# Stores of a tile issued by ScalarE in place of SyncE, in a spectral and gradient kernel

## Chip, cores and metric

One Trainium2 chip, one of its cores. The metric is the time of one execution in device microseconds; where several runs are compared, their median.

## What is computed

The input is x of 8 images, 512 x 512 pixels, 32 channels in 16 groups of two, in float32. Cut to what matters:

```python
# _gn: normalisation over (rows, columns, 2 channels) of each group
# layer 0: spectral convolution of the 32 x 32 lowest modes
xf = rfft2(_gn(x)); low = xf[:, :32, :32, :]
y = irfft2(pad(einsum('bxyc,xycd->bxyd', low, W)))
x = x + y
# layer 1: magnitude of the gradient of the normalised sum
p = _avg_pool3_same(_gn(x))
x = x + sqrt(sobel_x(p)**2 + sobel_y(p)**2 + 1e-6)
```

## The kernel before, in words

There are three passes. The forward pass reads all of x once and makes the low modes and the statistics (up to about 900 us). The modes pass mixes the channels of the modes. The gradient pass, from about 975 us to the end, is where the change lies: it reads x again, adds the inverse transform y, makes the gradient and writes the output.

The gradient pass goes through 16 turns (an image and one half of its channels each). A turn has 9 tiles of two blocks of rows, `TILES`; a tile has 8 steps, `HG`, one for each group of two channels (g = 0 to 7; g = 6 is the seventh). A last, short turn treats the bottom strips of all images. A tile of x lies in `xb`, which has three slots; tile k uses slot k % 3. The result is written over x in the same slot, then stored, and then the tile k + 3 is loaded there.

In each step, for step number s:

- TensorE makes y of step s (`yps`, line 935), in some steps a column of the next turn's transform (`spread`, `mps`, line 913), in the seventh step the ghost columns of the next tile (line 968, the first reader of a newly loaded tile), then the second half of the gradient of step s - 3 and the first half of step s - 2 (`gps`, line 994; each half is four matmuls of the high part `phi` and four of the low part `plo`, and twice as many in the first tile of a turn).
- VectorE adds the squares of s - 4 (line 1166), adds y to x (line 1149), makes the low part of s - 1 (line 1157) and writes the result of s - 5 (line 1176).
- ScalarE makes the high part of s - 1 (`phi`, line 1080), the square root of s - 5 (`mag`, line 1098), the squares of s - 3 out of PSUM (`sq`, line 1088), in some steps a copy of `g_t` (line 1052) or `aside` (line 1062), and in the seventh step the ghost columns (line 1071).

The lags are `LAG_HI, LAG_LO, LAG_FIRST, LAG_SECOND, LAG_SQ, LAG_SUM, LAG_MAG, LAG_OUT = 1, 1, 2, 3, 3, 4, 5, 5`. So the last result of a tile is written in the fifth step of the next tile (g = 4). `gps` has two buffers: the first half of step s waits until the square of step s - 2 has been read out (line 1007). Each engine works off its own list in the written order, and semaphores link the lists. SyncE waits for the last result of tile k, stores it (four DMAs of 448 KB, and four small ones more in the first tile of a turn, lines 808 and 810), waits until these stores have landed, and loads tile k + 3 (eight DMAs of 256 KB, line 778). GpSimd fetches the modes of the next turn and puts rows of y aside for the strips. `alone(engine, passed)` is an increment of a semaphore that carries a further wait.

Of the kernel before, what the change touches and what calls it, by code (L numbers as in the profile page):

```python
# [49 lines left out]
CH = C // CG  # L50
HG = GROUPS // CG
PH = 4
ROWS = P // PH
UP = W // PH
UG = UP + 2
SPAN = UG * GROUP
RB = 2
VALID = ROWS - 4
# [5 lines left out]
STEPS = TILES * HG  # L64
XSLOTS = 3
# [120 lines left out]
def need(engine, semaphore, count):  # L186

    if not (isinstance(count, int) and count <= 0):
        engine.wait_ge(semaphore, count)


def alone(engine, passed):


    engine.sem_inc(passed, 1)
# [452 lines left out]
def gradient_pass(nc, sb, ps, sem, x, out, od, strip_y, ew_hi, ew_lo, eh_t, hmat, ghost_t, mean1,  # L648
# [5 lines left out]
    LAG_HI, LAG_LO, LAG_FIRST, LAG_SECOND, LAG_SQ, LAG_SUM, LAG_MAG, LAG_OUT = 1, 1, 2, 3, 3, 4, 5, 5  # L654
# [3 lines left out]
    with ExitStack() as gr:  # L658
        xb = sb("xb", [P, XSLOTS, RB, UG, CH], at=gr)
# [15 lines left out]
        x_out = [sem(f"x_out{i}") for i in range(XSLOTS)]  # L675
# [3 lines left out]
        mag_done, out_done = sem("mag_done"), sem("out_done")  # L679
# [5 lines left out]
        passed = sem("gradient_passed")  # L685
# [36 lines left out]
        def spread_channel(s):  # L722

            number = s.tile * 2 + s.g // 4
            return number if s.g % 4 == 0 and s.tile < TILES - 1 and not (isinstance(s.turn, int) and s.turn >= TURNS - 1) else None
# [12 lines left out]
        def g_channel(parity, c):  # L738

            return g_t[:, parity, c // GROUP, :, :, c % GROUP]  # L740
# [22 lines left out]
        def stores(n, k):  # L763

            each = 16 * PH * (TILES // XSLOTS)
            if k % XSLOTS == 0:
                return n * (each + 16 * PH) + 16 * PH * (k // XSLOTS + 2)
            return n * each + 16 * PH * (k // XSLOTS + 1)

        with nc.Block() as block:  # L770
            @block.sync
            def _(sp):

                def load(n, k):
                    for r in range(RB):
                        row = (RB * k + r) * VALID
                        for e in range(PH):
                            sp.dma_start(xb[e * ROWS:(e + 1) * ROWS, k % XSLOTS, r, 1:1 + UP, :],  # L778
                                         x[n, row:row + ROWS, e, :].rearrange("h (u c) -> h u c", c=CH)
                                         ).then_inc(x_in[k % XSLOTS], 16)  # L780

                def of_strip(b, e, first=0):
                    at = e * ROWS + b % (B // RB) * STRIP
                    return slice(at + first, at + STRIP), b // (B // RB)

                def load_strip(cg):
                    for b in range(B):
                        for e in range(PH):
                            rows, r = of_strip(b, e)
                            sp.dma_start(xb[rows, cg, r, 1:1 + UP, :],  # L790
                                         x[cg * B + b, STRIP0:, e, :].rearrange("h (u c) -> h u c", c=CH)
                                         ).then_inc(x_in[cg], 16)

                def load_strip_y(cg):

                    sp.wait_ge(y_done, (TURNS - 1) * STEPS)
                    sp.wait_ge(strip_done, (TURNS - 1) * HG)
                    sp.wait_ge(strip_out, 16 * PH * (HG // 2) * B * (cg + 1))
                    for r in range(RB):
                        sp.dma_start(strip_ys[:, cg, r].rearrange("p g v -> p (g v)"),  # L800
                                     strip_y[cg * RB + r].rearrange("e b h g v -> (e b h) (g v)")).then_inc(strip_in, 16)

                def store(n, k):
                    slot, row = k % XSLOTS, RB * k * VALID + 2
                    for e in range(PH):
                        first = e * ROWS + 2
                        dst = out[n, row:row + RB * VALID, e, :].rearrange("(r h) (u c) -> h r u c", r=RB, c=CH)
                        sp.dma_start(dst, xb[first:first + VALID, slot, :, 1:1 + UP, :]).then_inc(x_out[slot], 16)  # L808
                        if k == 0:
                            sp.dma_start(out[n, 0:2, e, :].rearrange("h (u c) -> h u c", c=CH),  # L810
                                         xb[e * ROWS:e * ROWS + 2, slot, 0, 1:1 + UP, :]).then_inc(x_out[slot], 16)

                def turn(n, last=False):
                    for k in range(TILES):

                        sp.wait_ge(out_done, n * STEPS + (k + 1) * HG)
                        store(n, k)
                        if last and k in (0, TILES - 1):
                            load_strip_y(1 if k else 0)
                        after = k + XSLOTS  # L820
                        if last and after >= TILES + CG:
                            continue

                        sp.wait_ge(x_out[k % XSLOTS], stores(n, k))
                        if last and after >= TILES:
                            load_strip(after - TILES)
                        else:
                            load(n + after // TILES, after % TILES)

                for half in range(2):  # L830
                    for part in range(2):
                        for twice in range(2):
                            sp.dma_start(first_modes[half * SIDE:(half + 1) * SIDE, :, part, twice].bitcast(F32),  # L833
                                         od[0].rearrange("(t r) (c v) -> t r c v", t=2, c=C)[part, :, 0:CH]
                                         ).then_inc(first_staged, 16)
                for k in range(XSLOTS):
                    load(0, k)
                with sp.Fori(0, TURNS - 1) as n:
                    turn(n)
                turn(TURNS - 1, last=True)  # L840
                for cg in range(CG):
                    sp.wait_ge(out_done, TURNS * STEPS + (cg + 1) * HG)
                    for b in range(B):
                        for e in range(PH):
                            rows, r = of_strip(b, e, 2)
                            sp.dma_start(out[cg * B + b, STRIP0 + 2:, e, :].rearrange("h (u c) -> h u c", c=CH),
                                         xb[rows, cg, r, 1:1 + UP, :]).then_inc(x_out[cg], 16)
                for slot in range(XSLOTS):
                    sp.wait_ge(x_out[slot], stores(TURNS - 1, TILES - XSLOTS + slot) + (16 * B * PH if slot < CG else 0))
# [195 lines left out]
            def _(act):  # L1045
                A = nc.scalar

                def keep_g(m, parity, c, src):

                    act.wait_ge(g_ps, 2 * (m * CH + c + 1))  # L1050
                    alone(act, passed)
                    A.activation(g_channel(parity, c), src[:, :, 0:HALF_G], ACT.Copy).then_inc(g_done, 1)  # L1052
# [21 lines left out]
                def high_x(s):  # L1074
                    if not s.exists:
                        return
                    act.wait_ge(x1_done, s.number + 1)

                    need(act, grad_done, 2 * (s.number + 1 - PARTS))
                    A.activation(wide(phi[:, s.three]), x_of(s), ACT.Copy).then_inc(hi_done, 1)  # L1080

                def squares(s):
                    if not s.exists:
                        return
                    act.wait_ge(grad_done, 2 * (s.number + 1))

                    need(act, sum_done, s.number - 1)
                    A.activation(sq[:, s.two], gps[s.two][:], ACT.Square).then_inc(sq_done, 1)  # L1088
# [20 lines left out]
                for c in range(CH):  # L1109
                    keep_g(0, 0, c, banks[c % len(banks)])  # L1110
                ghost_columns(Step(0, 0, 0, 0))

                def turn(n, parity):
                    def emit(s, lagged):
                        high_x(lagged(LAG_HI))
                        magnitude(lagged(LAG_MAG))
                        squares(lagged(LAG_SQ))
                        c = spread_channel(s)
                        if c is not None:
                            keep_g(n + 1, 1 - parity, c, mps)  # L1120
                        put_aside(s)
                        ghost_columns(next_tile(s))
                    steps(n, parity, emit)
# [97 lines left out]
```

## Time and profile before

| | us |
|---|---|
| median of 3 runs | 4731.84 |
| lowest and highest run | 4731.21, 4737.86 |
| the profiled execution | 4694.97 |
| its span | 4693.4 |
| TensorE busy in it | 4122.4 |
| ScalarE busy in it | 3137.7 |

The profile is of one execution. PE is TensorE, PEld its weight loads, DVE VectorE, ACT ScalarE, POOL GpSimd, SPq the queue of SyncE, which issues DMAs. Times in the timeline are microseconds from the start of the span, and a merged row goes from the first start to the last end of its instructions. DMA issues are not counted as busy time. "issue" is time in which an engine waited for nothing that the profile shows.

### The profile page before, as it was taken

How to read it: one execution, taken by the hardware profiler on the slowest of the kernel's cores; microseconds unless marked ns; L12 is line 12 of the kernel's file. 1: busy time of each engine (PE TensorE's matmuls, PEld its weight loads, DVE VectorE, ACT ScalarE, POOL GpSimd, SP SyncE). 2: the span in 40 equal slices, each digit the busy share in tenths (PEclk: the TensorE clock that was granted, in tenths of full speed). 3: DMA queues.
4: the chain of work that ended last, by engine and by line, in shares of the span. 5: the costliest groups of instructions: out<-in, count | busy, mean ns of one | idle time of the engine just before them, and what ended most of it. 6: DMA issues, size and time to landing. Idle time of an engine off the chain costs nothing.

```text
span 4693.4 us, 136611 instructions
## 1 busy us (share of the span) xinstructions
PE 4122.4 (88%) x48474; PEld 2563.2 (55%) x48474; DVE 3815.7 (81%) x5959; ACT 3137.7 (67%) x4490; POOL 549.0 (12%) x1025
## 2 busy tenths in 40 slices
PE   5899886369999989999998999899989998999984
PEld 2334333246666665656565666566656665666553
DVE  5999996558888878878887889788978897888874
ACT  1222223448887877877787878787878887887764
POOL 2000000011111111111111111111111111111000
PEclk9999997579999999999999999999999999999997
DMA  9999993077777767776766767677767776777764
GB/s 296 389 379 381 384 388 125 1 185 172 168 175 169 173 153 164 165 172 152 170 165 154 173 159 177 146 170 163 182 153 173 171 181 161 167 171 167 181 133 100
DMA packets 203101, 893.06 MB, mean 190 GB/s; under 512 B 53425, under 2 KB 53874, under 8 KB 130738
## 3 DMA queue, kind: packets, MB, share of 16 engines
q1 hardware_dynamic: 177202, 859.92, 68.3%
q0 software_dynamic: 25216, 24.37, 2.4%
q8 instruction: 388, 6.36, 0.6%
q14 instruction: 295, 2.42, 0.2%
HBM read 603.03 MB, written 281.09 MB: 188 GB/s over the span
## 4 chain that ended last, share of the span: by engine, by line
PE 69%; issue 6%; DMA 1%; SPq 1%; ACT 0%; DVE 0%; POOL 0%; POOLq 0%; ACTq 0%; DVEq 0%
PE gps L994 50%; PE yps L935 15%; PE mps L913 3%; PE mps L935 1%; DMA strip_y<-aside 0%; DMA g_t<-strip_y 0%; DMA out_dram<-xb 0%; SPq L808 0%; ACT aside L1062 0%; PE mps L968 0%; DMA xb<-x_dram 0%; SPq L833 0%; DMA first_modes<-mixed_modes 0%; SPq L778 0%; POOL stage L873 0%
## 5 line engine op out<-in xcount | busy, mean ns | idle before, releaser
L994 PE MATMUL gps<-phi,hmat 64*128 64x512 f32 (+1 forms) x10368 | 1636.9, 400 | 20.8 <-issue 15.3
L1088 ACT ACTIVATE sq<-gps 128x1024 f32<-128x1024 f32 x1168 | 1199.6, 1027 | 556.6 <-PE gps L994 556.5
L994 PE MATMUL gps<-plo,hmat 64*128 64x512 f32 (+1 forms) x10368 | 1519.6, 375 | 31.4 <-issue 31.3
L994 PEld LDWEIGHTS gps<-phi,hmat 64*128 64x128 f32 x10368 | 869.6, 189 | 559.1 <-issue 464.1
L994 PEld LDWEIGHTS gps<-plo,hmat 64*128 64x128 f32 x10368 | 962.7, 189 | 220.1 <-issue 43.9
L1149 DVE TENSOR_TENSOR xb<-xb,yps 128x520 f32<-128x520 f32 x1152 | 798.0, 693 | 310.6 <-PE yps L935 310.0
L1166 DVE TENSOR_TENSOR ssum<-sq 128x512 f32<-128x512 f32 x1168 | 808.7, 692 | 294.7 <-ACT sq L1088 222.0
L1098 ACT ACTIVATE mag<-ssum,eps_t,gscale 128x512 f32<-128x512 f32 x1152 | 939.2, 815 | 0.0
L1176 DVE SCALAR_TENSOR_TENSOR xb<-xb,mean,mag 128x516 f32<-128x516 f32 x1152 | 865.2, 751 | 23.6 <-issue 23.2
L935 PE MATMUL yps<-g_t,eh_t 64*32 64x260 f32 x18432 | 809.4, 398 | 81.5 <-issue 80.3
L1157 DVE TENSOR_TENSOR plo<-xb,phi 128x520 fp32r<-128x520 f32 x1168 | 811.6, 695 | 23.1 <-ACT phi L1080 0.6
L1080 ACT ACTIVATE phi<-xb 128x520 fp32r<-128x520 f32 x1168 | 780.4, 668 | 15.8 <-issue 13.1
L340 DVE BATCH_NORM_STATS2 bn<-xa 128x6 f32<-128x512 f32 x1024 | 615.6, 678 | 92.4 <-DMA xa<-x_dram 89.3
L274 PE MATMUL zps<-xa,fh_t 128*64 128x512 f32 x2048 | 471.8, 603 | 86.4 <-DMA xa<-x_dram 82.3
L935 PEld LDWEIGHTS yps<-g_t,eh_t 64*32 64x32 f32 x18432 | 215.9, 105 | 451.2 <-issue 408.1
L314 ACT ACTIVATE zs<-zps 128x512 f32<-128x512 f32 x128 | 76.5, 598 | 516.8 <-PE zps L274 516.8
L274 PEld LDWEIGHTS zps<-xa,fh_t 128*64 128x64 f32 x2048 | 175.1, 138 | 369.0 <-issue 364.1
L873 POOL CAST stage<-raw 128x256 fp32r<-128x256 f32 x240 | 109.6, 457 | 1874.2 <-PE mps L913 1677.3
L1052 ACT ACTIVATE g_t<-mps 128x520 f32<-128x520 f32 x244 | 160.1, 656 | 230.5 <-PE mps L913 230.5
L865 POOL DMA_DIRECT2D raw<-mixed_modes x484 | 284.3, 592 | 194.9 <-POOL stage L873 191.0
L885 POOL DMA_DIRECT2D strip_y<-aside x256 | 129.3, 506 | 1038.9 <-ACT aside L1062 809.6
L913 PE MATMUL mps<-ew_lo,stage 64*128 64x260 f32 x960 | 136.7, 292 | 59.6 <-POOL stage L873 49.8
(105 smaller groups left out, 1418.4 us busy)
## 6 DMA issues: line engine op xcount, KB each, us to landing
xb<-x_dram SPq DMA_DIRECT2D x1152, 256.0 KB, 6.0
xa<-x_dram SPq DMA_DIRECT2D x128, 2048.0 KB, 14.1
out_dram<-xb SPq DMA_DIRECT2D x576, 448.0 KB
raw<-mixed_modes POOLq DMA_DIRECT2D x484, 32.0 KB, 5.1
mixed_modes<-split SPq DMA_DIRECT2D x8, 1024.0 KB
strip_y<-aside POOLq DMA_DIRECT2D x256, 16.2 KB, 5.6
g_t<-strip_y SPq DMA_DIRECT2D x4, 1040.0 KB, 12.7
wt<-w_dram POOLq DMA_DIRECT2D x32, 128.0 KB, 12.0
```

What stands on the lines that cost most here:

```text
L274: last = nc.tensor.matmul(zps[j % ZRING][h * RI:(h + 1) * RI], fh_t[:, t], xa[:, j % XRING, t, h * 512:(h + 1) * 512], start=(t == 0), sto ...
L340: last = nc.vector.bn_stats(bn[:, k, g, i], v[:, :, :, GROUP * g:GROUP * (g + 1)])
L865: pool.dma_start(raw[half * SIDE:(half + 1) * SIDE, c % STAGES], src.rearrange("r t d v -> r (t d) v")).then_inc(staged[c % STAGES], 16)
L935: last = T.matmul(dst[e * ROWS:(e + 1) * ROWS], eh_t[rows, cols], g_columns(rows, parity, g, e), start=True, stop=True)
L994: last = T.matmul(gps[s.two][:, d].rearrange("p (r v) -> p r v", r=RB)[:, blocks], hmat[rows, v, d, near], part[rows, s.three, blocks, u * ...
L1080: A.activation(wide(phi[:, s.three]), x_of(s), ACT.Copy).then_inc(hi_done, 1)
L1088: A.activation(sq[:, s.two], gps[s.two][:], ACT.Square).then_inc(sq_done, 1)
L1098: A.activation(mag[:, s.two, :, 0:UP * GROUP], ssum[:, s.two].rearrange("p (r v) -> p r v", r=RB), ACT.Sqrt, bias=eps_t[:], scale=gscale[: ...
L1149: V.tensor_tensor(x_of(s), x_of(s), wide(y), ALU.add).then_inc(x1_done, 1)
L1157: V.tensor_tensor(wide(plo[:, s.three]), x_of(s), wide(phi[:, s.three]).bitcast(F32), ALU.subtract).then_inc(lo_done, 1)
L1166: V.tensor_tensor(ssum[:, s.two], sq[:, s.two, 0], sq[:, s.two, 1], ALU.add).then_inc(sum_done, 1)
L1176: V.scalar_tensor_tensor(dst, dst, mean1[:, bass.ds(s.column, 1)], m.rearrange("p (u c) -> p u c", c=GROUP), ALU.add, ALU.add).then_inc(ou ...
```

## The change

SyncE no longer waits for the result and no longer issues the stores; it still waits for their landing and issues the loads. ScalarE gets `store`, with the wait for the result and the same DMAs, and calls it in the seventh step of the next tile, after the squares and ahead of the copies of that step. `done` is the step eight steps back, thus in the tile before.

```diff
                 def turn(n, last=False):
                     for k in range(TILES):
 
-                        sp.wait_ge(out_done, n * STEPS + (k + 1) * HG)
-                        store(n, k)
                         if last and k in (0, TILES - 1):
                             load_strip_y(1 if k else 0)
...
             def _(act):
                 A = nc.scalar
 
+                def store(n, k):
+                    act.wait_ge(out_done, n * STEPS + (k + 1) * HG)
+                    alone(act, passed)
+                    slot, row = k % XSLOTS, RB * k * VALID + 2
+                    for e in range(PH):
+                        first = e * ROWS + 2
+                        dst = out[n, row:row + RB * VALID, e, :].rearrange("(r h) (u c) -> h r u c", r=RB, c=CH)
+                        act.dma_start(dst, xb[first:first + VALID, slot, :, 1:1 + UP, :]).then_inc(x_out[slot], 16)
+                        if k == 0:
+                            act.dma_start(out[n, 0:2, e, :].rearrange("h (u c) -> h u c", c=CH),
+                                         xb[e * ROWS:e * ROWS + 2, slot, 0, 1:1 + UP, :]).then_inc(x_out[slot], 16)
...
                         squares(lagged(LAG_SQ))
+                        done = lagged(HG)
+                        if s.g == LAG_OUT + 1 and done.exists and not done.strip:
+                            store(done.turn, done.tile)
                         c = spread_channel(s)
```

The function `store` taken from SyncE is the same but for the engine and the wait, which stood in `turn`.

## Rows read from the trace of the kernel before

**Rows 1.** The page: span, busy time and share of each engine, chain by engine.

```profile
span 4693.4 us, 136611 instructions
...
PE 4122.4 (88%) x48474; PEld 2563.2 (55%) x48474; DVE 3815.7 (81%) x5959; ACT 3137.7 (67%) x4490; POOL 549.0 (12%) x1025
...
PE 69%; issue 6%; DMA 1%; SPq 1%; ACT 0%; DVE 0%; POOL 0%; POOLq 0%; ACTq 0%; DVEq 0%
```

**Rows 2.** Stretches, gradient pass: us, busy us by engine, granted clock, DMA share, GB/s.

```profile
1030.00:2030.00 1000.00, 945.88 (x12094) 618.90 (x12092) 850.19 (x1302) 806.66 (x1147) 152.57 (x285) 0.98 0.71 168
...
sum 3570.00, PE 3329.89 PEld 2176.79 DVE 2980.85 ACT 2825.62 POOL 512.79; mean PE 832.47 PEld 544.20 DVE 745.21 ACT 706.41 POOL 128.20
```

**Rows 3.** Waits of ScalarE in the gradient pass: us in total, times, longest.

```profile
ACT sq L1088 <- PE gps L994: 533.0, 770, 11.1
```

**Rows 4.** Line 808, SyncE's stores: ns min/median/max, first and last start.

```profile
L808 SPq DMA_DIRECT2D out_dram<-xb x576: 319/754/2814, 1031.5 to 4608.8; - x192
```

**Rows 5.** Timeline of SyncE's queue: start us, us from first start to last end.

```profile
2378.80 0.35 SPq L808 DMA_DIRECT2D out_dram<-xb  x1
...
2384.65 1.72 SPq L810 DMA_DIRECT2D out_dram<-xb  x1
...
2399.51 5.11 SPq L808 DMA_DIRECT2D out_dram<-xb  x4
2410.87 3.87 SPq L778 DMA_DIRECT2D xb<-x_dram  x8
2422.23 4.16 SPq L808 DMA_DIRECT2D out_dram<-xb  x4
```

**Rows 6.** Waits of SyncE in the gradient pass.

```profile
SPq L778 <- DMA out_dram<-xb: 844.7, 141, 7.6
```

**Rows 7.** Waits of TensorE in the gradient pass: its only one for a load.

```profile
PE mps L968 <- DMA xb<-x_dram: 0.4, 1, 0.4
```

**Rows 8.** Timeline of all engines, one tile's seventh step and after.

```profile
2404.64 1.03 ACT L1088 ACTIVATE sq<-gps 128x1024 f32<-128x1024 f32 x1 [0.66 <-PE gps L994]
...
2405.69 0.40 ACT L1071 ACTIVATE xb<-mps 64x32 f32<-64x32 f32 x2
...
2405.99 0.67 ACT L1080 ACTIVATE phi<-xb 128x520 fp32r<-128x520 f32 x1
...
2406.55 0.82 ACT L1098 ACTIVATE mag<-ssum,eps_t,gscale 128x512 f32<-128x512 f32 x1
...
2407.32 1.03 ACT L1088 ACTIVATE sq<-gps 128x1024 f32<-128x1024 f32 x1
...
2408.71 0.73 PE L994 MATMUL gps<-phi,hmat 64*128 64x512 f32 x4
...
2409.74 0.63 PE L994 MATMUL gps<-phi,hmat 64*128 64x512 f32 x4
...
2410.20 0.64 PE L994 MATMUL gps<-plo,hmat 64*128 64x512 f32 x4
...
2424.46 0.65 PE L935 MATMUL yps<-g_t,eh_t 64*32 64x260 f32 x9 [1.45 <-issue]
...
2425.03 0.73 PE L994 MATMUL gps<-phi,hmat 64*128 64x512 f32 x4
...
2427.58 0.24 PE L968 MATMUL mps<-xb,ghost_t 64*32 64x32 f32 x8
```

**Rows 9.** Timeline of TensorE after a gap of 3.52 us.

```profile
2323.83 0.40 PE L935 MATMUL mps<-g_t,eh_t 64*32 64x260 f32 x1 [3.52 <-issue]
...
2324.16 0.98 PE L994 MATMUL gps<-phi,hmat 64*128 64x512 f32 x4
...
2326.64 1.06 PE L994 MATMUL gps<-plo,hmat 64*128 64x512 f32 x4
```

**Rows 10.** Stretches: the slow matmuls after that gap, columns as in rows 2.

```profile
2324.00:2327.00 3.00, 3.00 (x15) 2.30 (x16) 0.00 (x0) 0.94 (x2) 0.00 (x0) 0.58 0.84 197
```

**Rows 11.** Line 778, the eight loads of one tile.

```profile
DMA to landing us min/median/max: 3.3/6.1/8.7
```

More of the change, by code:

```diff
@@ L801, in load_strip_y @@
                                      strip_y[cg * RB + r].rearrange("e b h g v -> (e b h) (g v)")).then_inc(strip_in, 16)
[L803 to L811, printed above, removed]
                 def turn(n, last=False):
                     for k in range(TILES):
-                        sp.wait_ge(out_done, n * STEPS + (k + 1) * HG)
-                        store(n, k)
                         if last and k in (0, TILES - 1):
```

## The prediction

> **What bounds the kernel now.** I read the page first. The span is 4693.4 us, TensorE is busy for 88% of it, and the chain that ended last is TensorE work for 69%, with no share worth naming for ScalarE or SyncE [rows 1]. The table of stretches shows the same for the gradient pass, in which all stores lie: of 1000 us TensorE is busy for 946, VectorE for 850, ScalarE for 807 [rows 2]. So TensorE sets the pace, but ScalarE has only some 190 us per 1000 to give away, and gives them in small pieces. Its list of waits names them: before a square it waits 770 times for the gradient matmuls, 533 us in all [rows 3], about 0.7 us each and 3.7 us per tile of eight steps (there are 143 tiles in that stretch). That is the size to hold against anything put on ScalarE.
>
> The first store is issued at 1031.5, the last at 4608.8 us [rows 4]; 143 tiles lie between, 25.0 us each on average. The tile that I follow below is one of the shorter ones: its stores start at 2399.51 and the next ones at 2422.23, 22.7 us later [rows 5].
>
> SyncE holds nobody back: it waits 844.7 us in all for stores to land before it loads [rows 6], and TensorE waits for a load once in the pass, for 0.4 us [rows 7].
>
> **The change part by part.**
>
> Taken from SyncE: the wait for the result and four stores a tile (eight at the first tile of a turn). Only the load was queued behind them, and that needs their landing anyway. Worth nothing, either way.
>
> Put on ScalarE: one wait and the stores. The wait is free: the result is there when the old stores start, at 2399.51, and ScalarE's square of the seventh step ends at 2404.64 + 1.03 = 2405.67 [rows 8]. The issues are not free. One store holds SyncE's queue for 319 ns at least, 754 in the median and 2814 at most [rows 4], and the four fill 5.11 us from the first start to the last end [rows 5]. The eight of a first tile run from 2378.80 to 2384.65 + 1.72 = 2386.37, 7.6 us [rows 5]. No row shows a store issued by ScalarE. The bounds are 4 x 0.32 = 1.3 us and 5.1 us; I take 5.1, since transfers, shapes and DMA engines are those of SyncE's row, and at that time no load is in flight from SyncE's queue that could have made its issues long.
>
> The Trainium skill speaks for the lower bound. "DMA: Bandwidth & Descriptors", section "Issuing engines are not separate DMA queues", says that issuing from several engines saves only the sequencer's time to start a DMA, usually small beside the transfer. By that the hold would be next to nothing and the sum that of the first rival below; the trace does not agree on "small" for these stores, with its 5.11 us [rows 5].
>
> Queued behind the stores on ScalarE are the ghost columns of the same step, and then the next step's high part (phi), square root and square. Today they run back to back, from the ghosts at 2405.69 to the start of the square at 2407.32, which ends at 2408.35 [rows 8]: 2.66 us. If the stores begin when the square before has ended, at 2405.67, they end at 2410.8 and the next square ends at 2413.4. If the sequencer issues while that square still runs, from 2404.64, it is 2412.4. TensorE's first half gradient writes the PSUM buffer that this square reads; it begins at 2409.74 [rows 8], so the slack today is 1.4 us. TensorE would thus stand from 2409.7 to between 2412.4 and 2413.4: 2.7 to 3.7 us a tile, and I take 3.2. VectorE's low part waits for phi, but phi is ready 1.7 us ahead of the square, and the ghosts are wanted a step later, so neither ends last. After that ScalarE needs 2.36 us from the start of phi to the end of the square [rows 8], against 2.68 us from one square to the next at TensorE's pace; it catches up, and the stall is paid once a tile.
>
> What the stall does to TensorE's clock. After an idle of 3.52 us four groups of matmuls run from 2324.16 to 2326.64 + 1.06 = 2327.70, 3.54 us [rows 9]; undisturbed they run from 2408.71 to 2410.20 + 0.64 = 2410.84, 2.13 us [rows 8]. The granted clock of the slow stretch is 0.58 of full speed [rows 10], that is, the lower level (1.2 GHz) for most of it. So 1.4 us are lost. After an idle of 1.45 us the next group takes 0.73 us as usual [rows 8], and nothing is lost. The stall forecast, 3.2 us, is nearer to the first: I add 1.3 us per tile, bounds 0 and 1.4.
>
> What is given back. TensorE's idle time in the pass is 3570 - 3330 = 240 us [rows 2], 1.7 us per tile, most of it "issue" (the profile shows nothing that TensorE waits for), in single gaps like that of 3.52 us. Some of these gaps would lie inside the new stall. I take off 0.7 us per tile, bounds 0 and 1.4.
>
> The load moves with the stores. It waits for their landing: the stores of 2399.51 are followed by the loads of 2410.87, 11.36 us on; the last of the eight is issued 3.6 us later (3.87 less 0.3) [rows 5], and the slowest landing of a tile is 8.7 us [rows 11]. Together 23.6 us from the first store to the new tile in place. The stores start at 2404.7 to 2405.7, so it would be in place at 2428.3 to 2429.3; TensorE reads it at 2427.58 [rows 8], 0.7 to 1.7 us too early. That is with the old period. With the stall and the slow stretch the read comes 4.5 us later, and the load is hidden again. Only the shortest tiles and the latest landings still wait; I count 15 us in all, bounds 0 and 50.
>
> The sum: 144 x (3.2 + 1.3 - 0.7) = 547 us. Eight issues hold ScalarE 2.5 us longer than four, partly inside slower periods; I count 1.9 us for each of 16 first tiles, 30 us. Late loads 15 us. In all 592 us. The profiled execution took 4695.0 us, 1.6 us more than its span, which gives 5287. The runs' median, 4731.84, is 37 us above that one execution; with the same sum it gives 5324, and I say 5320.
>
> **The rivals.**
>
> Cheap issue, late load. ScalarE issues each store in 0.32 us. The hold of 1.3 us is then inside the slack of 1.4, and TensorE does not stop for a square. But nothing lengthens the tile either, and the load comes late by the 0.7 to 1.7 us above in each short tile; long tiles have room. Taken over all intervals between TensorE's reads of the next tile, with the same 23.6 us and the stores 1.5 or 2.5 us behind the read, I get 184 or 277 us: 4916 to 5009. For it the minimum of 319 ns, against it the median.
>
> Half the hold. The four issues take 2.5 to 4 us and TensorE's stall stays too short to bring its clock down: 144 x 1 to 2.5 us, some loads late: 5010 to 5160.
>
> No change. Cheap issue, and landings quicker than 8.7 us because stores and loads are on queues of their own: 4722 to 4741. Against it: they did not overlap before, since the load waits for the landing.
>
> Faster. Part of TensorE's 240 us of idle falls where stores have just begun; the gap of 1.45 us at 2424.46 comes some 2 us after the stores of 2422.23 [rows 5, 8]. If moving the stores away from there saved a third of it, the time would be 4652. It decides only if ScalarE's hold stays below the 1.4 us of slack and the load is not late.
> A rule of the Trainium skill points the same way: "Perfetto Trace Analysis", section "DMA Optimizations", advises one engine for inputs and another for outputs, above all in loops. By that rule loads would be freed of the stores ahead of them; the trace does not agree, since the loads wait for the landing [rows 6], which no queue of their own takes away.
>
> Larger. Nothing is given back and the stall and the slow stretch are at their high ends: 144 x (3.7 + 1.4) = 734, and 45 more: 5511.
>
> **How the numbers follow.** Forecast 0.58, its own range 5160 to 5480. Cheap issue with late loads 0.16, half the hold 0.11, no change 0.06, larger 0.05, faster 0.04. The range of 4920 to 5480 leaves out the last three and the edge of the first rival. About 0.2% is what a measurement of this kernel can tell from no change: faster by more 0.04, within it 0.06, slower by more 0.90.
>
> **What would show it.** ScalarE's queue shows the four stores filling about 5 us between a square and the ghost columns; the list of waits shows a new wait of TensorE's phi matmuls for ScalarE's square, some 140 times at about 3 us; the granted clock of the pass falls from 0.98 [rows 2] to about 0.9; the loads are issued some 6 us later within the tile, with hardly a wait of TensorE for them. It is wrong if the issues on ScalarE are short, if TensorE waits at the ghost matmuls for the load instead, or if the stall is hidden in the "issue" gaps.

## The result, and the profile after

The changed kernel takes 5378.3 us (median of 4 runs, 5367.8 to 5406.4) against 4734.9 us; the ratio is 1.137, with a 95% interval of 1.132 to 1.141. It is 643 us slower, where 5320 us had been predicted from 4732. A second measurement, e10 below, gave 1.138 (1.134 to 1.143).

The traces are of single executions. That of the kernel before took 4695 us, 40 us less than the median of its runs, and that of the changed kernel 5368 us, 10 us less. What follows as a difference between these two traces is therefore up to some 30 us larger than between typical executions.

The page after, with the lines that answer to [rows 1]:

```profile
span 5366.1 us, 136554 instructions
...
PE 4344.5 (81%) x48474; PEld 2688.9 (50%) x48474; DVE 3813.2 (71%) x5959; ACT 3109.5 (58%) x4490; POOL 563.2 (10%) x1025
...
PE 53%; ACTq 14%; issue 9%; ACT 4%; SPq 0%; POOL 0%; DMA 0%; DVE 0%; POOLq 0%; DVEq 0%
```

The new name is ACTq, ScalarE's queue: 14% of the chain that ended last are its DMA issues. TensorE executes the same 48474 matmuls in 222 us more. The work is the same and the granted clock is lower: 0.92 in the stretch of [rows 2], where it was 0.98.

```profile
1030.00:2030.00 1000.00, 849.84 (x10119) 549.94 (x10117) 713.52 (x1094) 671.18 (x963) 129.00 (x233) 0.92 0.60 140
```

The stores, now line 1043, to be held against [rows 4] (ns min/median/max): not cheaper on ScalarE, in the median dearer. By their place in the tile they differ: in the median of the tiles that are not the first of a turn, the four issues take 0.33, 0.33, 1.75 and 2.20 us (0.36, 0.36, 1.62 and 2.17 us on SyncE before). The first two are short, the last two long.

```profile
L1043 ACTq DMA_DIRECT2D out_dram<-xb x576: 325/1109/2907, 1039.6 to 5298.6; - x192
```

One tile of the changed kernel, all engines, the step that [rows 8] show of before:

```profile
2400.20 0.24 PE L956 MATMUL mps<-xb,ghost_t 64*32 64x32 f32 x8
...
2401.64 1.03 ACT L1088 ACTIVATE sq<-gps 128x1024 f32<-128x1024 f32 x1 [0.21 <-PE gps L982]
...
2401.85 5.06 ACTq L1043 DMA_DIRECT2D out_dram<-xb  x4
...
2407.11 0.40 ACT L1071 ACTIVATE xb<-mps 64x32 f32<-64x32 f32 x2 [4.44 <-issue]
2407.40 0.63 ACT L1080 ACTIVATE phi<-xb 128x520 fp32r<-128x520 f32 x1
...
2408.16 0.70 DVE L1160 TENSOR_TENSOR plo<-xb,phi 128x520 fp32r<-128x520 f32 x1 [4.16 <-ACT phi L1080]
2408.64 1.01 ACT L1088 ACTIVATE sq<-gps 128x1024 f32<-128x1024 f32 x1
...
2409.75 0.74 PE L982 MATMUL gps<-phi,hmat 64*128 64x512 f32 x4 [2.85 <-ACT sq L1088]
```

Read it downwards. The four stores start 0.2 us after the square has begun, so the sequencer does issue while the engine works, and they fill 5.06 us. ScalarE then stands idle for 4.44 us, ghosts, phi, root and square follow without a gap, and TensorE, 2.85 us late, starts in the moment in which the square ends. VectorE's wait of 4.16 us for phi is longer but ends 1.6 us before TensorE starts, so it costs nothing.

TensorE's waits in the gradient pass (us in total, times, longest):

```profile
PE gps L982 <- ACT sq L1088: 363.1, 117, 5.9
PE mps L923 <- ACT xb L1071: 99.7, 31, 4.5
PE yps L923 <- issue: 58.5, 32, 4.5
PE gps L982 <- issue: 56.6, 35, 4.4
PE mps L956 <- issue: 47.2, 7, 24.1
```

Added up, 363 us of new waits for the square, 100 for the ghost columns and 222 of slower matmuls are 685 us, against 673 us that the span grew by. The rest nearly cancels: less waiting for GpSimd (25 us after, 50 before), some 10 us more of "issue".

The last line hides something that is not an instruction gap. At the two strip tiles at the end TensorE waits 20 and 24 us at its ghost matmuls, and SyncE's queue shows why: 64 loads of strips are issued from 5209 on. The row merges two bursts of 32, from 5209 to 5220 and from 5256 to 5267.

```profile
5209.06 58.33 SPq L790 DMA_DIRECT2D xb<-x_dram  x64
```

```profile
5242.68 0.62 PE L956 MATMUL mps<-xb,ghost_t 64*32 64x32 f32 x8 [19.99 <-issue]
```

In the kernel before, TensorE waited 3.1 and 1.7 us at the first of these tiles and 13.5 us at the second, 18 us together. They are named "issue" although TensorE waits for a load there, so this name can hide a wait for a DMA.

### The profile page after: what moved, and what is told of

Read it like the earlier page. It is cut to its first block, busy times and chain, and to the rows that moved or that the text cites. A ratio compares the mean times of both kernels' runs of the same rounds, so it can differ in the third digit from the quotient of the medians.

```text
span 5366.1 us, 136554 instructions
## 1 busy us (share of the span) xinstructions
PE 4344.5 (81%) x48474; PEld 2688.9 (50%) x48474; DVE 3813.2 (71%) x5959; ACT 3109.5 (58%) x4490; POOL 563.2 (10%) x1025
## 4 chain that ended last, share of the span: by engine, by line
PE 53%; ACTq 14%; issue 9%; ACT 4%; SPq 0%; POOL 0%; DMA 0%; DVE 0%; POOLq 0%; DVEq 0%
PE gps L982 38%; ACTq L1043 13%; PE yps L923 11%; PE mps L901 3%; ACT sq L1088 2%; ACTq L1045 1%; PE mps L923 1%; ACT xb L1071 0%; ACT mag L1098 0%; ACT phi L1080 0%; DMA xb<-x_dram 0%; PE mps L956 0%; SPq L821 0%; DVE xb L1152 0%; ACTq L195 0%
## 5 line engine op out<-in xcount | busy, mean ns | idle before, releaser
L982 PE MATMUL gps<-phi,hmat 64*128 64x512 f32 (+1 forms) x10368 | 1719.4, 417 | 381.3 <-ACT sq L1088 365.3
L982 PE MATMUL gps<-plo,hmat 64*128 64x512 f32 (+1 forms) x10368 | 1579.7, 387 | 44.7 <-issue 44.6
L982 PEld LDWEIGHTS gps<-phi,hmat 64*128 64x128 f32 x10368 | 905.3, 198 | 1002.9 <-issue 912.7
L982 PEld LDWEIGHTS gps<-plo,hmat 64*128 64x128 f32 x10368 | 1012.4, 197 | 237.8 <-issue 55.4
L923 PE MATMUL yps<-g_t,eh_t 64*32 64x260 f32 x18432 | 846.1, 416 | 67.6 <-issue 64.4
L1179 DVE SCALAR_TENSOR_TENSOR xb<-xb,mean,mag 128x516 f32<-128x516 f32 x1152 | 864.6, 750 | 13.1 <-issue 12.5
L1080 ACT ACTIVATE phi<-xb 128x520 fp32r<-128x520 f32 x1168 | 767.3, 657 | 13.8 <-issue 11.5
L1071 ACT ACTIVATE xb<-mps 64x32 f32<-64x32 f32 x292 | 56.0, 192 | 684.8 <-issue 682.2
L861 POOL CAST stage<-raw 128x256 fp32r<-128x256 f32 x240 | 125.1, 521 | 2326.0 <-PE mps L901 2075.1
```

Source lines behind the costliest of these rows:

```text
L923: last = T.matmul(dst[e * ROWS:(e + 1) * ROWS], eh_t[rows, cols], g_columns(rows, parity, g, e), start=True, stop=True)
L982: last = T.matmul(gps[s.two][:, d].rearrange("p (r v) -> p r v", r=RB)[:, blocks], hmat[rows, v, d, near], part[rows, s.three, blocks, u * ...
L1179: V.scalar_tensor_tensor(dst, dst, mean1[:, bass.ds(s.column, 1)], m.rearrange("p (u c) -> p u c", c=GROUP), ALU.add, ALU.add).then_inc(ou ...
```

## The experiments

All ratios are against the kernel before on the same chip, with 95% intervals. e1, e2, e5, e6, e9 and e11 are edits of the kernel before, in which SyncE issues the stores; e3, e4, e7 and e8 are edits of the changed kernel. In the diffs "..." marks lines left out.

### The hold alone: e1_hold_only

In the diffs `hmat_flat` stands for the table `hmat` seen as 1536 columns of float32; the copies go to a tile that nothing reads, and the output is computed as before.

```diff
+        scratch = sb("scratch", [P, 3, 1536], at=gr)
...
                         squares(lagged(LAG_SQ))
+                        done = lagged(HG)
+                        if s.g == LAG_OUT + 1 and done.exists and not done.strip:
+                            for part in range(3):
+                                A.activation(scratch[:, part], hmat_flat, ACT.Copy)
```

> The kernel before with its stores on SyncE; at the place where the changed kernel issues the stores, ScalarE copies a table of 1536 columns three times into a scratch tile that nobody reads. From the 0.60 us of ScalarE's copy of 512 columns and the 1.03 us of its square of 1024 columns I estimate some 1.45 us for each, 4.3 us together, close to the 4.44 us that ScalarE stands idle in the changed kernel. Theory (the hold of ScalarE is the whole cost, the DMAs are not): nearly the time of the changed kernel, without the late strips at its end, 5290 to 5360 us, and TensorE waits some 2.7 us for the square in about 120 tiles. Rival (what costs is that the stores and with them the loads come later, or that they use another queue): within 1% of the kernel before, 4735 us.

Measured: 5165.9 us, 1.089 (1.086 to 1.092). ScalarE held for 4.13 us a tile with no DMA of its own brings back 8.9 of the 13.7 points, with the same two new waits of TensorE:

```profile
PE gps L995 <- ACT sq L1089: 251.1, 105, 3.0
PE mps L936 <- ACT xb L1072: 90.2, 31, 4.3
```

It missed its range by 125 us on the low side. The hold was shorter, 4.13 us against 4.44, and against 7.1 after a first tile of a turn.

### Lateness alone: e2_late_on_sync

```diff
-                        sp.wait_ge(out_done, n * STEPS + (k + 1) * HG)
+                        sp.wait_ge(sq_done, n * STEPS + (k + 1) * HG + 4)
                         store(n, k)
```

> The stores stay on SyncE, but wait there for the square of the seventh step of the next tile, so they start about where ScalarE starts them in the changed kernel, or 1 us later. Theory (the hold is the cost): no wait for a square; what is left is the price of late loads, which the prediction put at 184 to 277 us by the timeline's intervals, and the late strips of the last turn, some 30 us: 4920 to 5040 us, with TensorE waiting at its ghost matmuls for the load. Rival (lateness is the cost): 5300 us or more. Rival (the loads have room): 4735 to 4790 us.

Measured: 5167.4 us, 1.089 (1.085 to 1.093), between what was expected and the first rival, and with no wait for a square. TensorE waits at its ghost matmuls, which read the new tile. The trace names only a part of these waits as the load's; that most of the rest, named "issue", are also the load's is inferred from the line at which they stand:

```profile
PE mps L968 <- issue: 280.0, 76, 27.4
...
PE mps L968 <- DMA xb<-x_dram: 77.2, 28, 4.9
```

Late loads, taken alone, are thus as dear as the hold, and not a rival to be waved away. But the stores start here about 3.1 us behind TensorE's read of the next tile, where the changed kernel starts them 1.65 us behind (2401.85 less 2400.20 in the tile above). So it overstates the lateness of the change.

### Is an issue long for itself, or for want of room: e3_two_and_two and e4_four_places

Here and in e8, `store` takes the numbers of the DMAs to issue as a third argument, and `ready` stands for `done.exists and not done.strip`.

```diff
-                        if s.g == LAG_OUT + 1 and done.exists and not done.strip:
-                            store(done.turn, done.tile)
+                        if s.g in (LAG_OUT, LAG_OUT + 1) and done.exists and not done.strip:
+                            store(done.turn, done.tile, (0, 1) if s.g == LAG_OUT else (2, 3))
```

> ScalarE issues two of a tile's stores in the sixth step and two in the seventh. Theory (an issue is long only because the queue is full; the first two of four are short): each pair holds ScalarE for about 1.2 us, inside the 1.4 us of slack, and no wait for the square is left; the loads are late as in the changed kernel and not hidden by a stall, so 4735 + 100 to 280 us. Rival (each issue takes its share of 5.1 us wherever it stands): two holds of 2.5 us, each 1.1 us over the slack, some 320 us for them, 5050 to 5200 us.

```diff
                         high_x(lagged(LAG_HI))
+                        if s.g == LAG_OUT + 1 and ready:
+                            store(done.turn, done.tile, (1,))
                         magnitude(lagged(LAG_MAG))
                         squares(lagged(LAG_SQ))
...
+                        if s.g >= LAG_OUT and ready:
+                            store(done.turn, done.tile, ({5: 0, 6: 2, 7: 3}[s.g],))
```

> ScalarE issues one store at each of four places: after the square of the sixth step, after the high part and after the square of the seventh, after the square of the eighth. Theory (short issues if the queue has room): four holds of 0.35 us, no wait for the square, but the last store starts 2.7 us later than the first did in the changed kernel, and the load waits for it: late by 1 to 3 us in each tile, 4900 to 5100 us, TensorE's new waits being for the load. Rival (each issue 1.2 us wherever it stands): the same sum of holds but each inside the slack, so the same time; only the length of the issues tells the two apart.

Measured: e3 4950.7 us, 1.045 (1.042 to 1.047); e4 4799.3 us, 1.013 (1.009 to 1.018). The same 576 stores of the same size, first in e3, then in e4:

```profile
L1043 ACTq DMA_DIRECT2D out_dram<-xb x576: 325/331/2387, 1035.6 to 4882.9; - x192
```

```profile
L1043 ACTq DMA_DIRECT2D out_dram<-xb x576: 325/326/2062, 1033.8 to 4734.5; - x192
```

The median issue falls from 1109 to 331 and 326 ns. So an issue takes a third of a microsecond, and the long ones were long because of the stores just issued. That the sequencer waits there for room in a queue is a reading; the trace shows only that the length depends on what was issued shortly before. In e4 all four issues of a tile are short in the median; in e3 the fourth is still long, 1.75 us. The second pair comes 2.8 us behind the first and takes 2.53 us in the tile below, where the first takes 0.81. Some waits for ScalarE remain with it, 36 us at the square and 28 at the ghosts.

```profile
2415.27 0.81 ACTq L1043 DMA_DIRECT2D out_dram<-xb  x2
...
2418.05 2.53 ACTq L1043 DMA_DIRECT2D out_dram<-xb  x2
```

The time of e3 lies in the range of its theory, but those 64 us are only a part of its 213. In its trace "issue" waits are 332 us against 199 before, and matmul time is 85 us more.

The expectation for e4 was wrong in the other part: its last store starts a step later than the changed kernel's first, and yet it lost only 62 us and not 165 or more. But the changed kernel's own last store starts no earlier, 4.5 us behind TensorE's read in the median, against 4.4 in e4, and is then held for 2.2 us. The queues of one tile of e4, which TensorE reads at 2430.00, show the rest: the last store is issued in 0.33 us, and the load follows its start by 5.1 us.

```profile
2428.88 1.05 ACTq L1043 DMA_DIRECT2D out_dram<-xb  x2
2432.15 0.33 ACTq L1043 DMA_DIRECT2D out_dram<-xb  x1
2434.83 0.33 ACTq L1043 DMA_DIRECT2D out_dram<-xb  x1
```

```profile
2439.93 0.32 SPq L778 DMA_DIRECT2D xb<-x_dram  x1
```

The load starts 9.9 us after the read, where it is 12.8 us in the changed kernel (2413.00 less 2400.20); the medians are 10.1 and 12.9 us. What counts for the load is when the last store has landed. It is not all that counts for the time: in e3 the loads start 10.1 us behind the read as well, and e3 loses 151 us more than e4. Of the difference between their traces, 60 us are waits for ScalarE, 40 us "issue" and 48 us matmul time.

### The hold matched to the changed kernel: e5_hold_matched

The diff is against e1.

```diff
-        scratch = sb("scratch", [P, 3, 1536], at=gr)
+        scratch = sb("scratch", [P, 5, 1536], mybir.dt.bfloat16, at=gr)
+        short = sb("short", [P, 200], mybir.dt.bfloat16, at=gr)
...
-                            for part in range(3):
+                            for part in range(5 if done.tile == 0 else 3):
                                 A.activation(scratch[:, part], hmat_flat, ACT.Copy)
+                            A.activation(short[:], hmat_flat[:, 0:200], ACT.Copy)
```

> As e1_hold_only, but the copies into scratch are sized to the hold seen in the changed kernel: ScalarE stood idle there 4.44 us ahead of the ghost columns in an ordinary tile and 7.1 us after a first tile of a turn, where e1 held it for 4.13 us in every tile. Here it is three copies of 1536 columns and one of 200 (five and one after a first tile), some 4.45 and 7.2 us. The stores stay early on SyncE. Theory (the hold is the cost of the changed kernel, and its late loads are hidden in the stall): 5310 to 5380 us. Rival (hold and late loads add up, each giving half): no more than 5220 us.

Measured: 5238.5 us, 1.107 (1.102 to 1.112). ScalarE's timeline shows the hold, from 2429.64 to the ghosts at 2434.12:

```profile
2429.64 4.22 ACT L1123 ACTIVATE scratch<-hmat 128x1536 bf16<-128x1536 f32 x3
2433.76 0.36 ACT L1124 ACTIVATE short<-hmat 128x200 bf16<-128x200 f32 x1
2434.12 0.39 ACT L1073 ACTIVATE xb<-mps 64x32 f32<-64x32 f32 x2
```

```profile
PE gps L996 <- ACT sq L1090: 327.2, 108, 5.6
PE mps L937 <- ACT xb L1073: 97.9, 31, 4.6
```

The hold is 10.7 of the 13.7 points. The time lies between the two ranges, so neither the theory nor the rival held: 3 points remain that this hold doesn't give.

### Lateness matched: e6_late_matched

```diff
-                        sp.wait_ge(out_done, n * STEPS + (k + 1) * HG)
+                        sp.wait_ge(mag_done, n * STEPS + (k + 1) * HG + 2)
                         store(n, k)
```

> As e2_late_on_sync, which started its stores 3.3 us behind TensorE's read of the next tile where the changed kernel starts them 1.65 us behind. Here SyncE waits for the square root that ScalarE makes just ahead of the square of the seventh step, so the stores start within 0.5 us of where ScalarE starts them. By the intervals between the reads in the kernel before and 23.6 us from store to tile in place, the lateness sums to 206 us for 1.65 us (and to 368 us for 3.3 us, where e2 lost 428 with its late strips). Theory: 206 us and 30 to 40 us for the strips, 4960 to 5000 us. Rival (the lateness alone is as dear as in e2 whatever the start): 5140 to 5170 us.

Measured: 4931.5 us, 1.042 (1.036 to 1.047), 193 us; a little under the expectation. The stores start 1.2 us behind TensorE's read in the median, not 1.65 (the read counted from when TensorE was ready for it). With 1.2 us the same sum over the intervals of the kernel before gives 167 us, and the strips' waits (22.5 and 19.1 us) are 23 us more than before: 190 us. The total agrees, but the trace doesn't make it up in this way. The waits at the ghost matmuls, two rows of e6, then one of the kernel before:

```profile
PE mps L968 <- issue: 119.6, 51, 22.5
...
PE mps L968 <- DMA xb<-x_dram: 31.6, 18, 3.9
```

```profile
PE mps L968 <- issue: 21.4, 8, 13.5
```

These are 129 us more, strips included: some 106 us for the tiles, where the sum has 167. Beside them stand 76 us more of matmul time and 52 us more of "issue" at other lines, less 23 us for GpSimd. So "first store to tile in place in 23.6 us" gave about the right total, in part by luck; the lateness also costs clock and "issue" time that the sum doesn't contain.

### One step earlier: e7_sixth_step

```diff
-                        if s.g == LAG_OUT + 1 and done.exists and not done.strip:
+                        if s.g == LAG_OUT and done.exists and not done.strip:
                             store(done.turn, done.tile)
```

> The changed kernel with all four stores one step earlier, after the square of the sixth step. The ghost columns are no longer behind them, the loads come 2.65 us earlier. Theory (the hold of ScalarE's square sets the time): the waits for the square stay at 2.85 us in every tile and those for the ghost columns (100 us) turn into waits for the square, 5310 to 5380 us. Rival (the place in the tile, the ghosts behind the stores or the late load, matter): under 5250 us.

Measured: 5234.5 us, 1.107 (1.102 to 1.112), under the range of the theory and in that of the rival. It is ScalarE with its real stores, and it costs what e5 costs with none. So ScalarE's queue as such is not the 3 points: they vanish when the same stores come 2.7 us earlier. The loads then start 10.2 us behind the read and not 12.9, and the waits for the ghost columns fall from 100 to 65 us, since the stores no longer stand ahead of them.

### Four places, earlier: e8_half_step_earlier

```diff
                         high_x(lagged(LAG_HI))
+                        if s.g in (LAG_OUT, LAG_OUT + 1) and ready:
+                            store(done.turn, done.tile, (2 * (s.g - LAG_OUT),))
                         magnitude(lagged(LAG_MAG))
                         squares(lagged(LAG_SQ))
...
+                        if s.g in (LAG_OUT, LAG_OUT + 1) and ready:
+                            store(done.turn, done.tile, (2 * (s.g - LAG_OUT) + 1,))
```

> Four places as in e4_four_places, each half a step to a step earlier: behind the high part and behind the square of the sixth and of the seventh step, so the last store starts where the changed kernel starts its first. e4 lost 62 us, of which its last two strips account for some 25 and the lateness of the loads for little. Theory (an issue is short while the queue has room): the third and fourth store come when the first two have not drained, the last is held for some 1 us, still inside the slack of 1.4 us; 4745 to 4790 us. Rival (room is gone after two stores within 3 us): waits for the square of 1 us in most tiles, 4850 us or more.

Measured: 4738.7 us, 1.001 (0.998 to 1.003), 6 us under the range of the theory: the stores are on ScalarE, and the loss is gone. The loads start 8.4 us behind the read in the median (7.9 before). The four issues of one tile, between the engine's own operations; the third is the one that is held:

```profile
2406.74 0.33 ACTq L1043 DMA_DIRECT2D out_dram<-xb  x1
...
2408.19 0.33 ACTq L1043 DMA_DIRECT2D out_dram<-xb  x1
...
2408.92 0.62 ACTq L1043 DMA_DIRECT2D out_dram<-xb  x1
...
2410.94 0.33 ACTq L1043 DMA_DIRECT2D out_dram<-xb  x1
```

With SyncE's queue free of these stores, and the loads in time, nothing was won over the kernel before. Other placings were not tried; no experiment here was faster than the kernel before.

### Hold and lateness together: e9_hold_and_late and e10_change_again

e9 has the edits of e5 and e6 in one kernel; e10 is the changed kernel.

> The hold of e5_hold_matched and the late stores of e6_late_matched in one kernel, the stores still on SyncE. Alone the hold cost 10.7% and the lateness 4.2%; the changed kernel cost 13.7%. Theory (what the changed kernel adds to e5 is the lateness of stores and loads, which the stall hides in part): 13 to 14%, 5350 to 5400 us. Rival (the stall hides all the lateness, and the rest of the changed kernel's loss belongs to ScalarE's own queue): 10.5 to 11.5%, 5240 to 5285 us. Rival (they add in full): 15%, 5440 us.

> The changed kernel as it is, timed once more beside the kernel before on the chip on which the other experiments of this call run, so that e9_hold_and_late can be held against it. 1.137 times the kernel before, as in the first measurement, 1.13 to 1.145; if it were near 1.107 on this chip, e5_hold_matched would explain all of it.

Measured: e9 5381.4 us, 1.136 (1.131 to 1.140); e10 5389.9 us, 1.138 (1.134 to 1.143). Both lie in the ranges expected, e9 in that of the theory. ScalarE issues no DMA in e9, and yet the loss is that of the change, within intervals of half a point. So these two things together are enough to give it: a hold of ScalarE for 10.7 points, and late stores and loads for another 2.9, of the 4.2 that they cost by themselves. From e9:

```profile
PE gps L996 <- ACT sq L1090: 354.0, 112, 5.6
PE mps L937 <- ACT xb L1073: 98.0, 31, 4.6
PE gps L996 <- issue: 68.9, 49, 3.7
```

### Which of the two is late: e11_hold_late_loads

```diff
                         sp.wait_ge(x_out[k % XSLOTS], stores(n, k))
+                        alone(sp, passed)
+                        sp.wait_ge(mag_done, n * STEPS + (k + 1) * HG + 5)
```

(on top of e5, with the stores early)

> e5_hold_matched with its stores early, as there, but the loads held back on SyncE until ScalarE's square root of the second step of the tile after next, where the changed kernel issues its loads. e5 was 10.7% slower than the kernel before, e9_hold_and_late, with stores and loads late, 13.6%; TensorE does not wait for the loads in either, but has 76 us more of idle named issue and 66 us more of matmul time in e9. If it is the late loads (with the strips), 13 to 14% again; if it is the place of the stores, 10.5 to 11.5%; if each has a part, in between. I expect the place of the stores, since the strips' late loads show only some 15 us.

Measured: 5343.0 us, 1.128 (1.123 to 1.133), clear of e5 and just under e9 (their intervals touch). It lies between the two ranges, so the place of the stores, which was expected, is not the whole: late loads with early stores make 2.1 points. But they are later than meant. They start 14.3 us behind TensorE's read in the median, where it is 12.5 us in e9 and 12.9 us in the changed kernel. So the 2.1 points can't be set against the 2.9 as the loads' share; how these divide stays open. In its trace the waits of the ghost matmuls are not large:

```profile
PE gps L998 <- ACT sq L1092: 330.8, 110, 5.6
PE mps L939 <- ACT xb L1075: 98.5, 31, 4.6
PE mps L972 <- issue: 63.4, 26, 25.3
```

Of the 63 us, 48 are the two strips. Against e5 its span is 86 us longer: 59 us more of "issue" (33 of them at the ghost matmuls) and 35 us more of matmul time, with some 10 less for GpSimd.

## Why the prediction was right, and where it was not

**The hold.** Predicted: four issues fill 5.1 us on ScalarE as they did on SyncE. Measured 5.06 us in the tile shown. The rule of the Trainium skill quoted there ("DMA: Bandwidth & Descriptors", "Issuing engines are not separate DMA queues": the sequencer's time to start a DMA is usually small) fits one store with room, 0.33 us in e4 and e8; for four in a row the trace of the changed kernel does not agree. The same holds for the four that SyncE issued [rows 5], but there nobody was queued behind them.

**The stall.** Predicted 2.7 to 3.7 us by the slack of 1.4 us, taken as 3.2. Measured 2.8 to 2.9 us in most ordinary tiles: the low end, since the sequencer issues while the square still runs. After first tiles, with eight issues and 7.1 us idle, it is 5 to 6 us. Not every tile has it: the waits for the square are 117 and come to 363 us, where 144 x 3.2 + 30 = 491 us were forecast. The term was 128 us too high.

**The ghosts.** This step failed. "The ghosts are wanted a step later" holds for most tiles, but in the last tile of a turn TensorE's `put_aside` needs them before it goes on (line 946 of the kernel before). The prediction had this wait at nothing; it made 31 waits, 99.7 us. That these and the square's waits together, 463 us, come near to the forecast 491 is luck: one error stands against the other.

**The clock.** Predicted 1.3 us a tile, 187 us; TensorE's busy time grew by 222 us and the granted clock of the stretch fell from 0.98 to 0.92. The size was a little low. It doesn't come from the long stall alone: the late loads add matmul time without a hold (76 us in e6). Not every stall does it: after the one of 2.85 us shown above the next group took 0.74 us, as fast as ever.

**What is given back.** 101 us were taken off because some "issue" gaps would lie inside the stall. Between the traces before and after, "issue" went from 199 to 210 us, of which the late strips are 26 more, and GpSimd's share fell by 24 us. So it seems that little was given back, but the experiments show the two effects apart. With the hold alone "issue" fell to 151 us in e5, and with the stores one step earlier to 120 in e7. The late transfers then raise it again, from 151 in e5 to 227 in e9. The term was right in kind and too large, some 50 to 80 us.

**Late loads.** This step failed too, and not only in size. The prediction counted waits for the load and found them hidden in the stall; they are. But the strips, two bursts of 32 loads that the working didn't look at, cost 44 us under the name "issue", 26 more than before, where the prediction took from [rows 7] that TensorE waits for a load only once. And by e5 and e9 lateness under the hold costs 2.9 points, about 140 us, in a form that the sum had at nothing. Between e5 and e9 the span grows by 153 us: 76 are "issue", 67 matmul time, 23 waits for ScalarE, less 13 for GpSimd.

**What "issue" is here.** The kept traces say more than the name. The page lists a DMA queue of kind instruction:

```profile
q8 instruction: 388, 6.36, 0.6%
```

In the gradient pass of the kernel before, 76 of TensorE's waits named "issue" last 1 us or more. Of these, 74 end 1.0 to 2.1 us after a packet of this queue (16 KB each) has landed; the other two are at the strips. The gap of 3.52 us in [rows 9] ends at 2323.83, and such a packet ran from 2321.23 to 2322.59. In the changed kernel it is 58 of 61, in e5 48 of 51, in e9 73 of 76. Of the 142 waits of 1 us or more for ScalarE in the changed kernel only 8 end so. TensorE thus waits in these gaps for its next instructions. With the same number of packets, e9 has 73 such waits, 176 us, and e5 has 48, 99 us. The packets themselves take as long (1.2 us in the median in both), so it is their start that comes late for TensorE. That stores and loads in flight delay it fits this and isn't shown. Kernels without the full hold have much "issue" too (332 us in e3, 349 in e6, 199 before), but 246 us in e8 are no sign of it: e8 takes the time of the kernel before, and its traced execution is 44 us longer.

The terms, as the prediction added them up and as the traces before and after differ, in us:

| | predicted | measured |
|---|---|---|
| waits for the square, first tiles included | 491 | 363 |
| waits for the ghost columns | 0 | 100 |
| slower matmuls | 187 | 222 |
| given back, late loads, strips | -86 | -13 |
| sum | 592 | 672 |

So the total was met within 58 us of the median by luck as well as by the mechanism: a stall that was taken 128 us too long stands against ghost columns taken as free, a clock term that was too low and lateness that was nearly left out. The mechanism, the hold of ScalarE, carries 10.7 of 13.7 points (e5).

**The rivals.** "Cheap issue, late load" is what e6 built in another way: 184 to 277 us predicted, 193 measured, though only some 106 of them are waits for the load of a tile. "Faster" needed cheap issue and a load in time; e8 had both, in one placing, and gained nothing. The rule of the Trainium skill ("Perfetto Trace Analysis", "DMA Optimizations") that it may help if one engine takes the inputs and another the outputs, was followed in e8 for the stores of the tiles, and the measurement doesn't bear out that it helps here: 1.001 (0.998 to 1.003). The stores of the strips, at the end, stay on SyncE.

## What to carry to other kernels

Before DMAs are moved onto an engine that computes, take from the trace how long the whole burst holds the queue, and set it against the slack of the operation behind it; here 5.1 us against 1.4. If they have to go there, spread them one at a time between the engine's operations: the same four stores then took 0.33 to 0.62 us each and cost nothing that the runs can tell (e8). And follow the moved transfer to the next reader: here stores that began some 5 us later, with no hold at all, cost 193 us (e6), a good part of it in waits for the loads behind them.

## What the runs showed of the hardware

- A store of 448 KB is issued in 0.33 us on ScalarE when at most one other has been issued just before. Of four in a row the third takes 1.75 us and the fourth 2.20 us in the median, and the longest 2.9 us. The same stores take 0.36, 0.36, 1.62 and 2.17 us on SyncE.
- ScalarE's queue issues DMAs while the engine is still in an operation: the stores start 0.21 us after the start of a square of 1.03 us.
- TensorE's waits of 1 us or more that the profile names "issue" end 1.0 to 2.1 us after a 16 KB packet on an instruction queue has landed, in 74 of 76 cases in the kernel before. There are more of them when stores and loads run later: 73 in e9 against 48 in e5, with the same hold.
